# A new order of the first attention, with the context turned inside it, and a routing stage whose later rounds scale by matrix products

### What does this kernel compute?

```python
x = x + tanh(g_xattn[0]) * L0_xattn(ctx_768, layernorm(x), mask)
x = x + tanh(g_ffn[0])   * L0_ffn(layernorm(x))
x = x + tanh(g_xattn[1]) * L1_xattn(layernorm(x), ctx_768, ctx_768)
x = x + tanh(g_ffn[1])   * L1_ffn(layernorm(x))

def _sinkhorn(logits, n_iters=6, tau=1.0):
    t = logits / tau
    for _ in range(n_iters):
        t = t - logsumexp(t, axis=-2, keepdims=True)   # over the experts
        t = t - logsumexp(t, axis=-1, keepdims=True)   # over the tokens
    return exp(t)

affinity = _sinkhorn((x @ gate_query.T) / exp(log_temp))   # transposed to expert, token
gates, idx = top_k(affinity, 64)      # of the 112 tokens of a batch entry, for each expert
```

### Which lines change?

The first attention gets new orders on three engines. The split of the first expert's weights moves on ScalarE from the fourth place to behind the last scores; the second half of the context, the gains and the weights for the second attention's keys are loaded ahead of the experts' weights; the normalised context has a buffer of its own, so that the raw context stays. The raw context is turned inside the first attention (`rT`, twelve transposes and eight evictions), and the key weights are split there (`whigh` on ScalarE, the low half on GpSimd). In routing, the first Sinkhorn round is done as exponentials with the tokens on the partitions; the other five are each two small matrix products on TensorE and two reciprocals on VectorE, with the column scalings kept as vectors. Some key products are cut in thirds between them. For four of the fourteen key and value tiles the low half is made by TensorE with a negated identity during the choice of tokens, and evicted by ScalarE. The logits are laid out with the tokens on the partitions.

```diff
 XA0_ACT = [
...
+    ("cT", 0, 0), ("cT", 0, 1), ("xT", 0, 0), ("kv", 0, 0), ("kv", 0, 1), ("cT", 1, 0), ("cT", 1, 1), ("lat", 0, 0),
+    ("kv", 0, 2), ("rrl", 0, 0), ("rrc", 0, 0), ("kv", 1, 0), ("hil", 0, 0), ("hic", 0, 0), ("hic", 0, 1), ("xT", 1, 0),
+    ("kv", 1, 1), ("kT", 0, 0), ("qT", 0, 0), ("lat", 1, 0), ("lat", 0, 1), ("sc", 0, 0), ("kv", 1, 2), ("sc", 0, 1),
+    ("rrl", 1, 0), ("pt", 0, 0), ("sc", 0, 2), ("hil", 1, 0), ("rrc", 1, 0), ("lat", 1, 1), ("sc", 0, 3), ("whigh", 0, 0),
+    ("pt", 0, 2), ("hic", 1, 0), ("hic", 1, 1), ("kT", 1, 0), ("qT", 1, 0), ("sc", 1, 0), ("sc", 1, 1), ("pt", 1, 0),
+    ("hT", 0, 0), ("sc", 1, 2), ("split", 0, 0), ("split", 0, 1), ("sc", 1, 3), ("rT", 0, 0), ("pt", 1, 2), ("rT", 0, 1),
+    ("rT", 1, 0), ("hT", 1, 0), ("rT", 1, 1),
 ]
...
                 sp.dma_start(core.ident[:], inp["ident"]).then_inc(ident_in, 16)
                 sp.dma_start(wkv[:], inp["w0kv"].rearrange("(c p) n -> p c n", p=CF)).then_inc(wkv_in, 16)
+                context(1)
                 sp.dma_start(wl[:], inp["w0l"].rearrange("(c p) n -> p c n", p=128)).then_inc(wl_in, 16)
-                context(1)
-                load_first(core, sp, 0)
+                sp.dma_start(core.rows[:, GAINS], inp["rows"][:, GAINS].broadcast_to([128, GAINS.stop - GAINS.start]))\
+                  .then_inc(gains_in, 16)
                 sp.dma_start(masks[:].rearrange("p b c -> p (b c)"), inp["mask"].broadcast_to([S, B * C]))\
                   .then_inc(mask_in, 16)
-                sp.dma_start(core.rows[:, 4:NROWS], inp["rows"][:, 4:NROWS].broadcast_to([128, NROWS - 4])).then_inc(rows_in, 16)
+                sp.dma_start(core.w1kv, inp["w1kv"].rearrange("(c p) n -> p c n", p=CF)).then_inc(core.w1_in, 16)
+                load_first(core, sp, 0)
+                sp.dma_start(core.rows[:, OTHERS], inp["rows"][:, OTHERS].broadcast_to([128, NROWS - OTHERS.start]))\
+                  .then_inc(rows_in, 16)
                 sp.dma_start(wo[:], inp["w0o"].rearrange("(c p) n -> p c n", p=128)).then_inc(wo_in, 16)
-                sp.wait_ge(zeroed, 1)
-                for b in range(B):
...
+                for e in range(1, STAGES - 1):
                     load_first(core, sp, e)
                 for e in range(RING):
                     load_second(core, sp, e)
...
                 power(crstd[:, 1, :], cve[:, 1, :], CP, CT)
+                pool.wait_ge(core.w1_hi_ready, 1)
+                pool.tensor_tensor(core.w1_lo, core.w1kv, core.w1_hi, ALU.subtract).then_inc(core.w1_lo_ready, 1)
                 for j in EARLY:
                     split_low(core, pool, j)
...
+CTX_LOW_BY_PE = (("k", 1, 3), ("v", 1, 0), ("v", 1, 1), ("v", 1, 2))
+DVE_AFTER_V = {1: ("k", 0, 3), 2: ("v", 0, 1), 3: ("k", 1, 0), 4: ("k", 1, 2)}
+DVE_AFTER_U = {1: ("v", 0, 0), 2: ("v", 0, 2), 3: ("k", 1, 1)}
+PE_PARTS = 3
...
+    def pe_less(self, pe, event):
+
+        what, b, j = event
+        n, bank, cT = self.at(*event), self.bank(event), self.core.cT1
+        pe.wait_ge(self.minus_ready, 2)
+        if what == "k":
+            pe.wait_ge(self.khi_ready, n)
+            for q, (c, w, z) in enumerate(self.terms()):
+                pe.matmul(bank[:, 0:C], w[:, c, j * 128:(j + 1) * 128], cT[:, b, c, z, :], start=(q == 0), stop=False)
+            pe.matmul(bank[:, 0:C], self.minus_second[:], self.khi[:, n % 3, :], start=False, stop=True).then_inc(self.k_less, 1)
...
+                for event in CTX_EVENTS:
+                    if event not in CTX_LOW_BY_PE:
+                        prep.pool(pool, event)
+                    if event == ("k", 0, 1):
+                        pool.memset(core.v[:, :, :, :, HD1:VW], 1.0)
+                        pool.memset(core.v[:, :, :, :, VW + HD1:2 * VW], 0.0)
...
+                prep.dve(dve, ("k", 0, 0))
                 dve.wait_ge(hi_ready, 1)
                 dve.tensor_tensor(core.norm_lo[:], xn[:], core.norm_hi[:], ALU.subtract)
+                prep.dve(dve, ("k", 0, 1))
+                prep.dve(dve, ("k", 0, 2))
                 dve.wait_ge(logits_written, 1)
...
-
-                step(dve.tensor_copy(left[:], aff[:]))
+                first = by_batch(logits[0:S, 0:BE])
+                step(dve.tensor_reduce(m[:], first, AX.X, ALU.max))
+                dve.tensor_tensor(by_batch(d[:]), first, widen(m[:], 2, E0), ALU.subtract).then_inc(d_ready, 1)
+                dve.wait_ge(e_ready, 1)
+                dve.tensor_reduce(s[:], by_batch(e[:]), AX.X, ALU.add).then_inc(s_ready, 1)
+                dve.wait_ge(l_ready, 1)
+                dve.scalar_tensor_tensor(out=by_batch(t[:]), in0=by_batch(d[:]), scalar=invt[:], in1=widen(ln[:], 2, E0),
+                                         op0=ALU.mult, op1=ALU.subtract).then_inc(t_ready, 1)
+                dve.wait_ge(tT_written, 1)
+                dve.tensor_reduce(um[:], tTb, AX.X, ALU.max, negate=True).then_inc(um_ready, 1)
+                dve.wait_ge(kernelT_ready, 1)
+                step(dve.tensor_scalar(first_u[:], others, us[:], None, ALU.add))
+                dve.reciprocal(u[:], first_u[:]).then_inc(u_ready, 1)
+                for i in range(1, SINKHORN):
+
+                    dve.wait_ge(vp_written, i)
+                    dve.reciprocal(v[:], vpb).then_inc(v_ready, 1)
+                    if i in DVE_AFTER_V:
+                        prep.dve(dve, DVE_AFTER_V[i])
+                    if i == SINKHORN - 1:
+                        dve.wait_ge(v_ready, i)
+                        dve.wait_ge(kernel_ready, 1)
+                        dve.tensor_tensor(by_batch(scaled[:]), by_batch(kernel[:]), widen(v[:], 2, E0), ALU.mult)\
+                           .then_inc(scaled_ready, 1)
+
+                    dve.wait_ge(up_written, i)
+                    dve.reciprocal(u[:], upb).then_inc(u_ready, 1)
+                    if i in DVE_AFTER_U:
+                        prep.dve(dve, DVE_AFTER_U[i])
+
+                dve.wait_ge(u_ready, SINKHORN)
+                step(dve.tensor_reduce(u1[:], u[:], AX.X, ALU.add))
+                dve.wait_ge(affT_written, 1)
+                step(dve.tensor_scalar(aff[:], affTb, u1[:], None, ALU.mult))
                 for r in range(CAP // 8):
-                    step(dve.max(best[:], left[:]))
-                    step(dve.match_replace(left[:], best[:], left[:], -1.0))
+                    of = left if r else aff
...
-                act.activation(aff[:], rows[:, 0:S], ACT.Exp).then_inc(aff_ready, 1)
-                for event in ACT_LAST:
-                    prep.act(act, event)
+                prep.act(act, ("k", 0, 3))
+                act.wait_ge(prep.minus_ready, 1)
+                act.activation(prep.minus_second[:], prep.minus[:], ACT.Copy, scale=core.col("pad_masks", 0))\
+                   .then_inc(prep.minus_ready, 1)
+                act.wait_ge(tscale, 1)
+                act.wait_ge(d_ready, 1)
+                act.activation(e[:], d[:], ACT.Exp, scale=invt[:]).then_inc(e_ready, 1)
+                act.wait_ge(s_ready, 1)
+                act.activation(ln[:], s[:], ACT.Ln).then_inc(l_ready, 1)
+                for j in range(CT):
+                    prep.act(act, ("v", 0, j))
+                act.wait_ge(um_ready, 1)
+                act.activation(kernelT[:], tTb, ACT.Exp, bias=um[:], accum_out=us[:]).then_inc(kernelT_ready, 1)
+                act.wait_ge(kernel_written, 1)
+                act.activation(kernel[:], kernelb, ACT.Copy).then_inc(kernel_ready, 1)
+                for j in range(H1 // HG):
+                    prep.act(act, ("k", 1, j))
+                prep.act_low(act, ("k", 1, 3))
+                prep.act(act, ("v", 1, 0))
+                prep.act(act, ("v", 1, 1))
+                prep.act_low(act, ("v", 1, 0))
...
+                for j in range(3):
...
                     last.then_inc(xT_written, 1)
+                prep.pe(pe, ("k", 0, 3))
...
-                for event in CTX_EVENTS:
-                    prep.pe(pe, event)
-                pe.wait_ge(aff_ready, 2)
+                for j in range(CT):
+                    prep.pe(pe, ("v", 0, j))
+                pe.wait_ge(t_ready, 1)
+                pe.transpose(tTb, t[:], ids).then_inc(tT_written, 1)
+                prep.pe(pe, ("k", 1, 0))
+                pe.wait_ge(kernelT_ready, 1)
+                pe.transpose(kernelb, kernelT[:], idr).then_inc(kernel_written, 1)
+                parts = iter([(("k", 1, j), part) for j in range(1, H1 // HG) for part in range(PE_PARTS)])
+                for i in range(1, SINKHORN):
+
+                    pe.wait_ge(u_ready, i)
+                    pe.matmul(vpb, kernelT[:], u[:], start=True, stop=True).then_inc(vp_written, 1)
+                    pe.matmul(upb, idr, others, start=True, stop=False)
+                    if i > 1:
+                        prep.pe(pe, *next(parts))
+                    pe.wait_ge(kernel_ready, 1)
+                    pe.wait_ge(v_ready, i)
```

(101 more changed lines are left out.)

213 lines of the change are left out of this document (84 added, 129 removed), and 14 rows, old and new, of tables (XA0_ACT, XA0_DVE, XA0_PE).

### What did one profiled run look like?

How to read it: one execution, slowest core, us unless ns; L and a number is a source line. 1 busy time by engine, 2 the same in 40 slices (tenths; PEclk the granted TensorE clock), 3 DMA queues, 4 the chain that set the end, 5 groups by cost and what they waited for, 6 DMA issues and landing times. The chain is left out here.

```text
span 440.1 us, 7743 instructions; the slowest of 8 cores (436.6 to 440.1 us)
## 1 busy us (share of the span) xinstructions
PE 326.8 (74%) x2818; PEld 256.9 (58%) x2818; DVE 272.4 (62%) x570; ACT 208.0 (47%) x492; POOL 168.0 (38%) x114
## 2 busy tenths in 40 slices
PE   1588885286179999999996177975177755699996
PEld 0234564254179889888894145754035533599996
DVE  3477553668874535445432878963854773989863
ACT  2446442254347566575650136761346732464731
POOL 2220000325175756657520945541723140355510
PEclk9889999559569999999999559995588975989999
DMA  6996100760013899999500852100034003044000
GB/s 181 275 303 225 61 1 0 199 247 1 0 52 132 308 328 291 319 293 319 167 2 0 227 160 91 56 1 1 5 138 144 2 2 142 1 144 145 1 1 22
DMA packets 36005, 54.89 MB, mean 125 GB/s; under 512 B 2548, under 2 KB 26624, under 8 KB 35840
## 3 DMA queue, kind: packets, MB, share of 16 engines
q1 hardware_dynamic: 35440, 54.16, 38.8%
q10 hardware_dynamic: 528, 0.24, 0.2%
HBM read 54.17 MB, written 0.23 MB: 124 GB/s over the span
## 5 line engine op out<-in xcount | busy, mean ns | idle before, releaser
L738 POOL TENSOR_TENSOR w_first<-w_staged,w_first 128x1024 f16<-128x1024 f32 x32 | 69.0, 2175 | 51.8 <-ACT w_first L729 50.8
L1628 POOL TENSOR_TENSOR m_split<-m_staged,m_split 128x1024 f16<-128x1024 f32 x24 | 50.9, 2126 | 52.8 <-ACT m_split L1621 52.8
L1237 PE MATMUL ex_yb<-w_second,ex_h 128*128 128x256 f32 x256 | 59.2, 384 | 0.2 <-DVE ex_yf L1128 0.2
L1237 PEld LDWEIGHTS ex_yb<-w_second,ex_h 128*128 128x128 f32 x256 | 47.4, 190 | 6.3 <-issue 0.5
L1225 PE MATMUL ex_hid<-ex_xT,w_first 128*128 128x128 f16 x768 | 47.7, 224 | 1.7 <-ACT ex_xT L1169 1.6
L1225 PEld LDWEIGHTS ex_hid<-ex_xT,w_first 128*128 128x128 f16 x768 | 45.1, 100 | 4.5 <-issue 4.3
L1182 ACT ACTIVATE ex_h<-ex_hid,b 128x128 f32<-128x128 f32 x128 | 36.6, 369 | 19.8 <-PE ex_hid L1225 19.8
L1133 DVE SCALAR_TENSOR_TENSOR ex_y<-ex_yf,ex_slot_gate,ex_y 128x256 f16<-128x256 f32 x16 | 32.3, 2021 | 9.3 <-ACT ex_y L1196 9.3
L1128 DVE TENSOR_TENSOR ex_yf<-ex_yb,b 128x256 f32<-128x256 f32 x16 | 6.8, 425 | 49.7 <-PE ex_yb L1237 49.7
L2158 PE MATMUL ex_z<-hT,m_split 128*128 128x224 f16 x192 | 25.1, 270 | 4.4 <-DVE ex_p L2084 4.4
L1621 ACT ACTIVATE m_split<-m_staged 128x1024 f16<-128x1024 f32 x24 | 24.8, 1047 | 5.4 <-PEq L102 3.6
(11 more groups left out here) (351 smaller groups left out, 729.4 us busy)
## 6 DMA issues: line engine op xcount, KB each, us to landing
w_staged<-in_w SPq DMA_DIRECT2D x16, 1024.0 KB, 10.3
w_second<-in_w SPq DMA_DIRECT2D x16, 1024.0 KB, 7.9
m_staged<-in_m_w SPq DMA_DIRECT2D x24, 512.0 KB, 5.5
b<-in_b SPq DMA_DIRECT2D x1, 2048.0 KB, 10.9
xa_wl<-in_w0l SPq DMA_DIRECT2D x1, 768.0 KB, 10.7
rows<-in_rows SPq DMA_DIRECT2D x1, 608.5 KB, 15.6
route_wkv<-in_w1kv SPq DMA_DIRECT2D x1, 576.0 KB, 5.7
xa_ctx<-in_ctx SPq DMA_DIRECT2D x2, 281.2 KB
```

What stands on the lines that cost most here:

```text
L738: eng.tensor_tensor(core.w_first[:, e % RING, 1, at], core.w_staged[:, e % STAGES, at], core.w_first[:, e % RING, 0, at], ALU.subtract).th ...
L1237: last = pe.matmul(yb[0:SLOTS, 0:D], h[:, e % 2, f, :], core.w_second[:, e % RING, f * D:(f + 1) * D], start=(f == 0), stop=(f == FC - 1))
L1628: eng.tensor_tensor(core.m_split[e][:, 1, n, :], core.m_staged[:, e % M_STAGED, n, :], core.m_split[e][:, 0, n, :], ALU.subtract).then_inc ...
```

### What were the times without the change?

| | before |
|---|---|
| time, median of 3 runs (lowest to highest) | 445.07 us (441.09 to 450.61) |
| the profiled execution's own time | 441.86 us |
| its span on the slowest core | 440.1 us |
| busy in the span: TensorE / VectorE / ScalarE / GpSimd | 326.8 / 272.4 / 208.0 / 168.0 us |
| TensorE busy and granted clock, 75 to 100 us | 13.42 of 25 us, 0.59 |
| TensorE busy and granted clock, 100 to 130 us | 14.61 of 30 us, 0.72 |
| TensorE busy and granted clock, 145 to 200 us | 55.0 of 55 us, 1.00 |
| DMA share, 100 to 130 us / 145 to 200 us | 0.01 / 0.95 |

### What did the forecast say?

The prediction took two unoverlapped stages, first attention and routing, ahead of experts that fill TensorE from 145 us, as setting the order. 3 + 12 = 15 us less, plus 2 us from earlier loads, gave 428 us, range 419 to 438.

### Faster or slower?

The edit saved 2.8% of the run time.

The changed kernel takes 431.29 us (median of 5 runs, 429.62 to 439.69) against 445.07 us before (5 runs, 441.09 to 450.61): a ratio of 0.9718, with a 95% interval of 0.9668 to 0.9768. The profiled execution took 432.62 us; its slowest core spans 430.8 us, and the median spans of the two groups of four cores are 424.5 and 426.2 us (438.8 and 438.4 us before). Executions in which the cores of one half of the chip, or of both, show a lower granted clock than the others take some per cent longer, and all ratios and comparisons here leave them out.

What follows compares the result with a forecast made beforehand.

Steps and rivals of the forecast that it cites:

- what is saved ahead of the experts: Before the first experts: nothing overlaps these stages and TensorE is full from 145 us, so savings move the end equally.
- the five new rounds: Routing, rounds after the first: 2.3 us each instead of 4.5 us, 11.5 us for five, 11 us gained.
- the first round: Routing: still a chain of exponentials, with key and value products ahead of its transposes; 7 us, 1 us gained.
- 1 us of loss ahead of the logits: Before routing's logits: three key products placed there cost 1 us.
- 1 us of gain behind the choice: Behind the choice of tokens: three low halves leave VectorE, gaining 1 us.
- routing as a whole: Rounds, key products before the logits and low halves behind the choice together: about 12 us gained.
- the front: First attention: removing ScalarE's 5.78 us wait counts 4 us, less about 1 us lost at the stage's end; 3 us gained.
- the loss in the added transposes: First attention: twelve added transposes and their evictions go mostly into gaps, with about 1 us lost at the stage's end.
- The 2 us that the prediction added for earlier loads: Whole kernel: 2 us more saved, called more likely than not, from loads issued earlier.
- The strongest way to the other side: In-order queues hold each routing round at 4.5 us and the turned context eats the front's gain: 441 us.

Runs made afterwards that it cites:

- the four variants of the changed kernel: Changed kernel with, separately: added first-attention work last; ScalarE's key-weight split later; four low halves back; GpSimd's subtractions out: 434.79; 430.33; 431.51; 427.92 and 424.52 us.
- the kernel with the added work last: Changed kernel with the raw context's turning and the key weights' split put behind the first attention's last output on all engines: 434.79 us, ratio to before 0.9806.

### Why was the prediction right and where it failed?

The forecast was 17 us less, and the kernel takes 13.8 us less (445.07 to 431.29 us). The main cause of these 13.8 us is the form of the Sinkhorn rounds. From the logits to the choice of tokens a core took 30.1 to 31.6 us before and takes 13.5 to 16.6 us after, and everything behind it follows the choice. With the old rounds kept and everything else taken out of their queues, the stretch still took 26.2 to 27.2 us, 3.9 us a round: so about 4 us of the old time were the preparation of the second attention standing in the way. The rest is that two products and two reciprocals, 2.1 us a round on average and 1.2 us in the shortest, replace a chain of twelve steps: two block transposes, three reductions and three subtractions on VectorE, and four steps on ScalarE. No run put the old rounds into the changed kernel.

Point by point. The prediction said that what is saved ahead of the experts moves the end by as much. From the experts' first product to their last output it is 117.3 us before and 117.4 us after: right. It gave the five new rounds 2.3 us each, 11.5 us; they took 10.5 us on the slowest core (9.6 to 11.5 us on the eight): right in size, but partly by luck, since four rounds took only 1.2 to 1.9 us and one 3.95 us, in which VectorE waited 2.06 us for GpSimd's part of a key tile. It gave the first round 7 us; its chain took 3.1 us: too much by some 4 us, since the value products ahead of its transpose ended in time. It counted 1 us of loss ahead of the logits; from the last output of the first attention to the last logit it is 5.6 to 5.8 us by core before, and after 6.0 us on three cores and 7.7 us on five: right in size. It counted 1 us of gain behind the choice from the low halves that leave VectorE. There it failed: the time from the choice to the experts' first product grew from 4.4 to 6.4 us, because TensorE's added products and ScalarE's evictions of them outlast the choice and put a table load of 1.28 us at the end of the stage. With the low halves back on GpSimd and VectorE, that stretch took 4.7 us on every core. The errors cancel by luck: the six rounds gave 14.3 us for the forecast 12, 0.7 us were lost ahead of the logits by the medians, behind the choice 2.0 us were lost where 1 us was to be gained, and routing as a whole gave 11.6 us for the forecast 12.

The step that failed is the front. The prediction counted 4 us from the removal of ScalarE's wait of 5.78 us for the first expert's weights, less 1 us lost at the end of the first attention: a gain of 3 us. The wait did go, and more than 4 us with it, 6.4 us at the first scores; but the stage ended 0.5 us later than before. The prediction looked for the loss in the added transposes. They cost nothing that shows: with GpSimd's three subtractions alone taken out of the stage's second half and the transposes left in, the last output came at 68.8 us and not at 75.8 us (75.3 us before the change), and the whole took 427.92 and 424.52 us. What took the gain back is those subtractions, moved there by the change (3.09 us for the key weights' low half, 2.1 us for each of two pieces of the first expert's). The first, and one of the two pieces, hold up a VectorE instruction on the chain until they have ended: a key subtraction of 0.55 us by 1.6 to 2.2 us, and on one core an addition of 0.43 us by 1.9 us, on the other seven a scaling of the identity of 0.28 us by 1.6 to 1.8 us. TensorE idles behind it (2.22 us in front of the keys' products on the slowest core), and its granted clock over 40 to 60 us is 0.69 to 0.83 on six cores where it was 1.00, which stretches the products that follow; on the other two it is 0.91, as on three cores with these subtractions away. The Trainium skill says under "SBUF — State Buffer", section "Who interferes with whom", that a VectorE instruction with two SBUF inputs contends with a GpSimd instruction that reads SBUF, and calls the port pair that the two share an exclusive lock. This case's trace agrees, the key subtraction ending only after GpSimd's, and the score evictions, which read PSUM and one SBUF tensor, keeping their 0.67 us beside it. A scaling of the identity, with one tensor and one scalar per partition as inputs, is held as well (1.9 to 2.1 us for 0.28 us); the section counts that operation among those that can contend for the shared ports.

The 2 us that the prediction added for earlier loads came, but not from there: the loads changed nothing in the experts' stage. The second attention ended 2.5 us sooner after the experts by the medians, with 62.5 to 66.1 us by core for 65.7 to 66.1 us before. In the four cores with 62.5 to 62.8 us the granted clock of 250 to 260 us is 1.00, in the other four 0.72 to 0.97. Why it is higher there is open, and the gain is no fixed one: in the four variants of the changed kernel, whose second attention is the same, the median core took 64.3 to 66.1 us for it, against 63.8 us in the changed kernel and 65.8 us before. That the forecast's 2 us were met is luck.

The strongest way to the other side, rounds held at their old 4.5 us by the queues, happened in one round of five (3.4 to 3.95 us by core, behind a key tile's low half from GpSimd).

### What carries over to other kernels?

Replace the form of a serial chain before its surroundings: here a round went from twelve steps to four, which was worth 10 to 13 us even against the old rounds with their queues cleared, and clearing the queues was worth 4 us. When work is moved out of a busy front, look at what its GpSimd instructions will then run beside: one elementwise subtraction of 2 to 3 us on GpSimd can hold a VectorE instruction of 0.3 to 0.55 us until it ends, and if TensorE waits for that one, the lower clock behind the wait can cost again. And work that is put into a stretch "for free" needs an end before the stretch's own, with every engine's tail counted, a table load too.

### What did the runs show of the hardware?

The stall follows GpSimd's instruction wherever it is put: with the key weights' split some 5 us later, the two key subtractions went from 3.18 to 1.03 us, and the next scaling of the identity from 0.28 to 1.98 us. The kernel before had the same stall in its old first round, 2.53 us for a subtraction of 0.27 us beside GpSimd's 3.08 us, so that the change moved it from one stage to another. Not every VectorE instruction beside GpSimd was held: score evictions and copies that read PSUM kept their 0.67 and 0.62 us. And a stall of 1.9 us on TensorE, at 60 to 62 us in the kernel with the added work last, was followed from 64 us to the stage's last product at 72 us by products at half speed, such as 1.60 for 0.91 us: the granted clock over 60 to 76 us was 0.54 to 0.65 on the eight cores.
